# A transposing DMA for the tokens, a fold made of transposes and two VectorE steps, and values and tokens moved to GpSimd's queue

### What is the reference?

```python
def quant4(x):
    ma = max(max(abs(x), axis=-1), 1e-6)
    return clip(round(x / ma * 7), -8, 7) * ma / 7

def attention(x, Wqkv, b, U, Wo):          # x: 1 x 4096 x 256, 16 heads of 16
    proj = quant4(x) @ ternary(Wqkv).T + b
    q = proj.reshape(B, N, h, dk).transpose(0, 2, 1, 3)
    k = v = proj.reshape(B, h, N, dk)
    q, k = rotary(q), rotary(k)
    ql, kl = q @ U, k @ U
    y = softmax(ql @ kl.T / sqrt(dk)) @ v
    return quant4(y) @ ternary(Wo).T

x = layernorm(x + attention(x, ...))
h = silu((x @ w1.T) * s1) * ((x @ w2.T) * s2)      # 256 -> 1024
h = gelu((h @ h1.T) * sh1); h = gelu((h @ h2.T) * sh2)
out = layernorm(x + (h @ w3.T) * s3)
```

### What does the change do?

The tokens of groups 1 to 7 are turned by a transposing DMA on SyncE's queue instead of by eight TensorE transposes and a VectorE copy out of PSUM; PR waits for that DMA. The step FO turns the whole accumulator with four transposes, VectorE copies the odd strips out of PSUM and adds the even ones to them, and normalises from SBUF. The stores of the values and the loads of the tokens of groups 3 to 7 go from SyncE's queue to GpSimd's, ahead of the weights. `SETUP_AT`, `VECTOR_AT` and the order of SyncE's queue are new: there are no XT steps for groups 1 to 7, and the others stand at other units. What is left out below declares the new tile and semaphores, and hands the old PSUM view to a fallback path.

```diff
--- before.py
+++ after.py
@@ -62,23 +62,22 @@
 BANKS_BEFORE = (7, 0, 1, 2, 3, 4, 5, 2, 5, 7)
 FEW = 4
 FIRST_PARTS = ((0, 4), (4, 8), (8, 16))
-SETUP_AT = {0: (KT_, 1, 0), 1: (KD, 2, 0), 2: (KD, 3, 0), 3: (XT, 0, 1), 4: (PR, 0, 1), 5: (PR, 1, 1), 9: (KT_, 0, 1),
-            10: (Q0, 1, OWN), 11: (KT_, 1, 1), 13: (XT, 0, 2), 14: (PR, 0, 2), 15: (PR, 1, 2), 17: (QT_, 0, OWN),
-            18: (KT_, 0, 2), 19: (QG, 0, OWN), 20: (QS, 0, OWN), 21: (FO, 0, 0), 24: (KT_, 1, 2), 26: (XT, 0, 3),
-            27: (PR, 0, 3), 28: (PR, 1, 3), 32: (KT_, 0, 3), 34: (FO, 0, 1), 36: (KT_, 1, 3), 38: (QT_, 1, OWN),
-            40: (QG, 1, OWN), 43: (XT, 0, 4), 44: (QS, 1, OWN), 45: (PR, 0, 4), 46: (PR, 1, 4), 50: (KT_, 0, 4),
-            52: (KT_, 1, 4), 53: (FO, 0, 2), 56: (XT, 0, 5), 58: (PR, 0, 5), 59: (PR, 1, 5), 62: (KT_, 0, 5),
-            66: (KT_, 1, 5), 71: (XT, 0, 6), 73: (FO, 0, 3), 74: (WS, 0, 0), 76: (PR, 0, 6), 77: (PR, 1, 6),
-            82: (KT_, 0, 6), 85: (KT_, 1, 6), 86: (XT, 0, 7), 88: (WT, 0, 0), 89: (FO, 0, 4), 90: (PR, 0, 7),
-            91: (PR, 1, 7), 98: (KT_, 0, 7), 101: (FO, 0, 5), 102: (KT_, 1, 7), 117: (FO, 0, 6)}
-VECTOR_AT = {0: [(QUANTISED, 1, 0)], 5: [(ROTATE, 1, 0)], 8: [(ROTATE, 1, 1)], 10: [(QUANTISE, 2, 0)],
-             13: [(QUERIES, 0, 0)], 15: [(ROTATE, 2, 0)], 20: [(ROTATE, 2, 1)], 23: [(QUANTISE, 3, 0)],
-             29: [(ROTATE, 3, 0)], 33: [(ROTATE, 3, 1)], 34: [(QUERIES, 0, 1)], 39: [(QUANTISE, 4, 0)],
-             47: [(ROTATE, 4, 0)], 48: [(ROTATE, 4, 1)], 52: [(QUANTISE, 5, 0)], 56: [(WSUMS, 0, 0)],
-             61: [(ROTATE, 5, 0), (ROTATE, 5, 1)], 66: [(QUANTISE, 6, 0)], 78: [(ROTATE, 6, 0)], 79: [(ROTATE, 6, 1)],
-             81: [(QUANTISE, 7, 0)], 92: [(ROTATE, 7, 0)], 98: [(ROTATE, 7, 1)]}
-
-DIRECT_AFTER = {5: 2, 8: 3}
+SETUP_AT = {0: (KT_, 1, 0), 1: (KD, 2, 0), 2: (Q0, 1, OWN), 3: (KD, 3, 0), 4: (PR, 0, 1), 5: (PR, 1, 1), 7: (KT_, 0, 1),
+            10: (KT_, 1, 1), 13: (QT_, 0, OWN), 15: (QG, 0, OWN), 16: (PR, 0, 2), 17: (PR, 1, 2), 18: (QS, 0, OWN),
+            20: (KT_, 0, 2), 26: (FO, 0, 0), 29: (KT_, 1, 2), 31: (PR, 0, 3), 32: (PR, 1, 3), 33: (FO, 0, 1),
+            36: (KT_, 0, 3), 39: (QT_, 1, OWN), 43: (KT_, 1, 3), 44: (QG, 1, OWN), 45: (QS, 1, OWN), 47: (PR, 0, 4),
+            48: (PR, 1, 4), 52: (KT_, 0, 4), 56: (FO, 0, 2), 61: (KT_, 1, 4), 64: (PR, 0, 5), 65: (PR, 1, 5),
+            69: (KT_, 0, 5), 72: (KT_, 1, 5), 76: (WS, 0, 0), 78: (FO, 0, 3), 79: (PR, 0, 6), 80: (PR, 1, 6),
+            83: (KT_, 0, 6), 87: (WT, 0, 0), 89: (FO, 0, 4), 91: (KT_, 1, 6), 94: (PR, 0, 7), 96: (PR, 1, 7),
+            100: (FO, 0, 5), 102: (KT_, 0, 7), 106: (KT_, 1, 7), 116: (FO, 0, 6)}
+VECTOR_AT = {0: [(QUANTISED, 1, 0)], 5: [(ROTATE, 1, 0)], 8: [(ROTATE, 1, 1)], 9: [(QUERIES, 0, 0)], 12: [(QUANTISE, 2, 0)],
+             17: [(ROTATE, 2, 0)], 20: [(QUANTISE, 3, 0)], 28: [(ROTATE, 2, 1)], 32: [(ROTATE, 3, 0)],
+             35: [(QUERIES, 0, 1)], 36: [(ROTATE, 3, 1)], 38: [(QUANTISE, 4, 0)], 48: [(ROTATE, 4, 0)],
+             55: [(QUANTISE, 5, 0)], 57: [(ROTATE, 4, 1)], 61: [(WSUMS, 0, 0)], 65: [(ROTATE, 5, 0)], 68: [(ROTATE, 5, 1)],
+             73: [(QUANTISE, 6, 0)], 82: [(ROTATE, 6, 0), (ROTATE, 6, 1)], 86: [(QUANTISE, 7, 0)], 96: [(ROTATE, 7, 0)],
+             97: [(ROTATE, 7, 1)]}
+
+DIRECT_AFTER = {8: 3, 5: 2}
 ORDER = BEFORE + [SETUP_AT[_u] for _u in sorted(SETUP_AT)] + [(FO, 0, G - 1)]
 USE = {_v: _k for _k, _v in enumerate(ORDER)}
 assert len(USE) == len(ORDER)
...
@@ -354,7 +357,7 @@
             if g == OWN:
                 v.wait_ge(own_in, 16)
             else:
-                v.wait_ge(x_in[g % 2], 16 * (g // 2 + 1))
+                v.wait_ge((x_in if g < 3 else x_later)[g % 2], 16 * (g // 2 + 1 if g < 3 else (g - 1) // 2))
             s.did(v.tensor_reduce(m[:, 0, :], src, AX.X, ALU.max, apply_absolute_value=True))
             s.settle()
             maxima(v, s, m)
@@ -369,8 +372,11 @@
         def round_tokens(v, g):
             k = TURN[g] % 2
             v.wait_ge(x_used, TURN[g] + 1)
-            if two_turns_before(g) is not None:
-                v.wait_ge(setup_full, USE[XT, 0, two_turns_before(g)] + 1)
+            before = two_turns_before(g)
+            if before in (OWN, 0):
+                v.wait_ge(setup_full, USE[XT, 0, before] + 1)
+            elif before is not None:
+                v.wait_ge(turned_in, 16 * before)
             v.tensor_scalar(qb[:, k, :, :], xq[:, k, :, :], ROUND, -ROUND, ALU.add, ALU.add).then_inc(q_ready, 1)
             v.wait_ge(q_ready, TURN[g] + 1)
 
@@ -490,7 +496,10 @@
                     for c in range(DC):
                         ins = pe.transpose(turned[:, k * DC + c, :], qb[:, TURN[g] % 2, k, c * P:(c + 1) * P], identb[:, :])
             elif what == PR:
-                pe.wait_ge(qT_saved, TURN[g] + 1)
+                if g in (OWN, 0):
+                    pe.wait_ge(qT_saved, TURN[g] + 1)
+                else:
+                    pe.wait_ge(turned_in, 16 * g)
                 for k in range(2):
                     for c in range(DC):
                         ins = pe.matmul(bank[:, k * D:(k + 1) * D], qTb[:, TURN[g] % 2, (2 * i + k) * DC + c, :], sgn[:, 0, c, :],
@@ -544,8 +553,7 @@
             elif what == FO:
                 pe.wait_ge(acc_saved, g + 2)
                 for t in range(TQ):
-                    ins = pe.matmul(folded[:, t, :, :].rearrange("p e f -> p (e f)"), accS[:, t * P:(t + 1) * P], fold[:, :],
-                                    start=True, stop=True)
+                    ins = pe.transpose(bank[:, t * P:(t + 1) * P], accS[:, t * P:(t + 1) * P], ident[:, :])
             ins.then_inc(setup_full, 1)
 
         def setup_act(act, what, i, g):
@@ -583,9 +591,6 @@
                 return
             v.wait_ge(setup_full, use + 1)
             if what == XT:
-                k = TURN[g] % 2
-                v.wait_ge(setup_full, USE[PR, 1, two_turns_before(g)] + 1)
-                v.tensor_copy(qTb[:, k, :, :].rearrange("p a b -> p (a b)"), bank.bitcast(BF16)).then_inc(qT_saved, 1)
                 v.wait_ge(qT_saved, TURN[g] + 1)
                 v.nop().then_inc(setup_read, 1)
             elif what == PR:
@@ -635,10 +640,15 @@
                 ternary_save_dve(v, 1, bank)
                 v.nop().then_inc(setup_read, 1)
             elif what == FO:
-                normalise_dve(v, s, g)
-                v.nop().then_inc(setup_read, 1)
-
-        def normalise_dve(v, s, g):
+
+                strips = bank.rearrange("p (t o e f) -> p t o e f", t=TQ, o=2, e=GH)
+                v.tensor_copy(both[:, :, :, :], strips[:, :, 1, :, 0:VW]).then_inc(odd_read, 1)
+                v.wait_ge(odd_read, g + 1)
+                v.tensor_tensor(both[:, :, :, :], strips[:, :, 0, :, 0:VW], both[:, :, :, :], ALU.add).then_inc(setup_read, 1)
+                v.wait_ge(setup_read, reads(use))
+                normalise_dve(v, s, g, both)
+
+        def normalise_dve(v, s, g, folded):
 
             s.did(v.reciprocal(rl[:, :, :], folded[:, :, :, DK]))
             s.settle()
...
@@ -690,6 +700,12 @@
             eng.wait_ge(q_out[i], 48)
             load_query_rows(eng, slice(max(2, 4 * i), 4 * i + 4), q_in[i])
 
+        def turn_tokens(eng, g):
+            k = TURN[g] % 2
+            eng.wait_ge(q_ready, TURN[g] + 1)
+            eng.wait_ge(setup_full, USE[PR, 1, two_turns_before(g)] + 1)
+            eng.dma_start_transpose(qTb[:, k, :, :], qb[:, k, :, :].rearrange("p t d -> p (t d)")).then_inc(turned_in, 16)
+
         def store_values(eng, g):
             eng.wait_ge(proj_saved, rotations(g, 1))
             n = TQ * H * VW
@@ -700,7 +716,8 @@
         def load_x(eng, g):
             if g >= 2:
                 eng.wait_ge(x_used, TURN[g - 2] + 1)
-            eng.dma_start(xg[:, g % 2, :, :], x_rows[:, g * TQ:(g + 1) * TQ, :]).then_inc(x_in[g % 2], 16)
+            eng.dma_start(xg[:, g % 2, :, :], x_rows[:, g * TQ:(g + 1) * TQ, :]).then_inc(
+                (x_in if g < 3 else x_later)[g % 2], 16)
 
 
 
...
@@ -1233,37 +1250,47 @@
             sp.dma_start(W[1][:, :, :], a["Wo"].rearrange("(c p) d -> p c d", p=P)).then_inc(W_in[1], 16)
             load_x(sp, 2)
             store_keys(sp, 0, 1)
+            turn_tokens(sp, 1)
             load_keys(sp, 0, 1)
             store_direct_keys(sp)
-            store_values(sp, 0)
-            load_x(sp, 3)
-            for i in range(2):
-                store_keys(sp, 1, i)
-                load_keys(sp, 1, i)
-            store_values(sp, 1)
+            store_keys(sp, 1, 0)
+            load_keys(sp, 1, 0)
+            store_keys(sp, 1, 1)
+            turn_tokens(sp, 2)
+            load_keys(sp, 1, 1)
+            store_queries(sp, 0)
             store_keys(sp, 2, 0)
+            load_queries(sp, 0)
             load_keys(sp, 2, 0)
-            store_queries(sp, 0)
-            load_queries(sp, 0)
+            turn_tokens(sp, 3)
             store_keys(sp, 2, 1)
             load_keys(sp, 2, 1)
```

(54 more changed lines are left out.)

### What does the profiler show before the change?

How to read it: one execution, slowest core, us unless ns; L and a number is a source line. 1 busy time by engine, 2 the same in 40 slices (tenths; PEclk the granted TensorE clock), 3 DMA queues, 4 the chain that set the end, 5 groups by cost and what they waited for, 6 DMA issues and landing times.

```text
span 399.9 us, 6321 instructions; the slowest of 8 cores (393.5 to 399.9 us)
## 1 busy us (share of the span) xinstructions
PE 364.5 (91%) x2351; PEld 169.7 (42%) x2352; DVE 234.0 (59%) x526; ACT 280.4 (70%) x331; POOL 15.3 (4%) x35
## 2 busy tenths in 40 slices
PE   1769997999999999999999999999945999999993
PEld 1444332333332323323323333223223788888883
DVE  4686278765596386752493524006579695775435
ACT  2436996679999999999899899999932541211230
POOL 2000000000000000000000000410050000000000
PEclk9985999899999999999999999999976999999999
DMA  6701836625575648829405802999279000000001
GB/s 171 197 2 30 172 101 150 161 81 140 132 210 138 197 87 185 181 70 188 117 2 147 173 1 62 181 310 306 93 208 329 4 1 2 0 0 0 2 3 56
DMA packets 29934, 45.88 MB, mean 115 GB/s; under 512 B 2687, under 2 KB 20942, under 8 KB 29898
## 3 DMA queue, kind: packets, MB, share of 16 engines
q1 hardware_dynamic: 26010, 33.16, 34.6%
q0 software_dynamic: 3216, 11.67, 9.8%
q10 hardware_dynamic: 672, 0.59, 0.6%
HBM read 30.91 MB, written 14.45 MB: 113 GB/s over the span
## 4 chain that ended last, share of the span: by engine, by line
PE 68%; DVE 15%; DMA 9%; issue 3%; ACT 2%; POOL 1%; SPq 0%; DVEq 0%; POOLq 0%
PE PS L718 23%; PE PS L710 16%; PE PS L903 15%; DMA h_r<-in_mlp 6%; PE PS L886 4%; DVE bits L808 3%; PE PS L505 2%; PE PS L547 2%; PE PS L496 2%; DMA KSD<-khl 2%; PE PS L515 2%; DVE TP L380 1%; PE PS L491 1%; DMA mask<-in_mask 1%; DMA W<-in_Wqkv 1%
## 5 line engine op out<-in xcount | busy, mean ns | idle before, releaser
L762 ACT ACTIVATE PB<-PS 128x1024 f32<-128x1024 f32 x256 | 239.6, 1071 | 18.6 <-PE PS L710 17.8
L718 PE MATMUL PS<-PB,values 128*17 128x512 f32 x1024 | 136.5, 605 | 1.7 <-ACT PB L762 0.9
L710 PE MATMUL PS<-QSL,KSL 49*128 49x512 f32 x512 | 100.9, 465 | 1.8 <-ACT PB L762 1.7
L710 PEld LDWEIGHTS PS<-QSL,KSL 49*128 49x128 f32 x512 | 41.9, 188 | 118.1 <-ACT PB L762 115.0
L951 ACT ACTIVATE hf_r<-PS,s 128x512 f32<-128x512 f32 x16 | 10.8, 689 | 45.9 <-PE PS L903 45.9
L718 PEld LDWEIGHTS PS<-PB,values 128*17 128x17 f32 x1024 | 17.1, 95 | 36.9 <-issue 30.6
L903 PE MATMUL PS<-hidden_b_r,h_r 128*128 128x512 f32 x128 | 29.3, 390 | 0.0
L903 PE MATMUL PS<-hidden_a_r,h_r 128*128 128x512 f32 x128 | 29.2, 389 | 0.0
L808 DVE TENSOR_TENSOR bits<-bits,h_r 128x512 int32<-128x512 int32 x32 | 22.1, 689 | 7.9 <-DMA h_r<-in_mlp 5.6
L903 PEld LDWEIGHTS PS<-hidden_a_r,h_r 128*128 128x128 f32 x128 | 24.0, 188 | 5.0
L903 PEld LDWEIGHTS PS<-hidden_b_r,h_r 128*128 128x128 f32 x128 | 24.0, 188 | 5.1
(11 more groups left out here) (156 smaller groups left out, 302.1 us busy)
## 6 DMA issues: line engine op xcount, KB each, us to landing
h_r<-in_mlp POOLq DMA_DIRECT2D x16, 512.0 KB, 14.2
KSD<-khl SPq DMA_DIRECT2D x30, 256.0 KB
KSL<-KSD SPq DMA_DIRECT2D x30, 256.0 KB, 5.0
VSD<-values SPq DMA_DIRECT2D x8, 544.0 KB, 8.1
xg<-in_x SPq DMA_DIRECT2D x8, 512.0 KB, 7.4
KSL<-KSD SPq DMA_DIRECT2D x30, 128.0 KB, 5.6
w_r<-in_mlp POOLq DMA_DIRECT2D x6, 512.0 KB, 10.2
QSD<-qhl SPq DMA_DIRECT2D x4, 256.0 KB
```

The lines of the kernel that those rows point to most:

```text
L710: ins = pe.matmul(PS[:, 2 * slot + e, :], KSL[r, key_slot, kt % 16 * P:(kt % 16 + 1) * P], QSL[r, g, :], start=True, stop=True, tile_posit ...
L718: ins = pe.matmul(ACC[i * 32:i * 32 + VW, :], V17[:, TQ * g + 2 * e + odd, unit, :], probs[odd][:, e * QW:(e + 1) * QW], start=unit == 0, ...
L762: act.activation(PB[:, pair % RING, :], PS[:, slot:slot + 2, :].rearrange("p a b -> p (a b)"), ACT.Exp).then_inc(probs_ready, 1)
```

### How fast was the old version?

| | |
|---|---|
| time, median of 3 runs | 402.76 us (402.41 to 404.29) |
| the profiled execution's own time | 401.82 us |
| its span, slowest core | 399.9 us (cores: 393.5 to 399.9) |
| busy: TensorE matmul / ScalarE / VectorE | 364.5 (91%) / 280.4 (70%) / 234.0 (59%) us |
| exponentials, line 762 | 256 of 1071 ns |
| sums, line 718; scores, line 710 | 136.5 us; 100.9 us busy |
| DMA | 45.88 MB, mean 115 GB/s |
| chain that ended last | PE 68%, DVE 15%, DMA 9%, issue 3% |

### What was expected?

TensorE and ScalarE were taken as nearly full in the stream, its end set by VectorE's weight wait and checks. -6.5 + 7.4 - 4 + 0.3 = -2.8 us, raised to a 4 us gain: 399.0 us, range 391 to 407.

### Faster or slower?

The edit saved 1.4% of the run time.

The changed kernel takes 397.05 us (median; kernel before 402.76 us). The ratio is 0.9856, with a 95% interval of 0.9828 to 0.9885, so about 5.7 us or 1.4% less. One of its five executions took 433.88 us, with the cores of one die at a granted clock of 0.81 to 0.83; the ratio compares executions without such a die.

A forecast was written before the change was run, and what follows sets the result against it.

The forecast's parts named there:

- what sets the end: End of the stream: VectorE waits for the second MLP weights until 283.53, does 16 checks, copies the accumulator at 296.89.
- what a TensorE step is worth: Inside the stream: 7.2 us of TensorE transposes and folds removed, counted as 3.5 us because ScalarE has little spare.
- the early waits: Between 60 and 80 us, setup steps wait for each other; 3 us gained of the 6 that ScalarE idles.
- the store: SyncE's queue after the last key step: the store no longer shares it with loads of both halves, 2 us gained.
- less traffic beside the weights: Weight loads near the stream's end: values written earlier (0.56 MB at some 300 GB/s), near 2 us gained.
- the shift of the last key step: Late in the stream: last key step moves from unit 102 to 106, 4 x 1.85 = 7.4 us later.
- the last fold: Behind the last accumulator's copy: the extra copy and add cost 0.3 us.
- some of the early wait: Final adjustment for waits between 60 and 80 us: some worth more, taking the gain from 2.8 to 4 us.
- The risk that was named: Between quantising and projecting: transposing DMA takes longer than four units, TensorE stands still, weights come 7.4 us late; about 407 us.

### Why the prediction came out right in direction and size though several of its terms were wrong

The forecast was 399.0 us (391 to 407), faster with a chance of 0.58; measured were 397.05 us.

**The main cause, as measured.** The change takes 9.1 us out of the stream of exponentials (median of the cores, 259.5 to 250.4 us), and TensorE's work accounts for nearly all. Within the stream TensorE is busy 6.9 us less (253.1 to 246.2) and idle 1.3 us less (5.9 to 4.6; medians, which don't add up exactly). With only the tokens turned by TensorE again the stream is 5.4 us longer and the kernel takes 403.07 us; with only the old fold it is 2.8 us longer and the kernel takes 402.12 us. That is 8.2 of the 9.1 us. But the end of attention is set by VectorE, which waits for the second set of MLP weights and then checks them and takes a maximum for 13.3 us before it copies the last accumulator. These weights come 4.1 us earlier (281.8 to 277.7 us), the copy comes 4.1 us earlier (295.1 to 291.0), and the kernel gains 5.7 us. Without those checks the same two kernels take 398.41 and 387.42 us, 11.0 us apart, and their copies 8.3.

**Right: what sets the end.** The prediction said that VectorE's wait for the weights and its 16 checks set the end of the stream, and took the end from there and not from TensorE or ScalarE. Leaving out the checks gave the changed kernel 8.6 us by the ratios, and its copy came 9.2 us earlier.

**Mis-sized: what a TensorE step is worth.** The prediction counted 3.5 us of gain for 7.2 us of TensorE steps, because ScalarE had only 2.3 us spare in 40. Its own row says otherwise: 2.3 in 40 are 15 us in a stream of 259.5, twice the steps. The runs say that a step counted in full: the seven folds in the stream, 7 x 0.42 = 2.9 us of TensorE, were worth 2.8 us, and the seven token turns, 7 x 0.62 = 4.3 us, were worth 4.3 us on the cores whose clock stayed up, and 5.4 on the median of all. TensorE was at 40.00 of 40 us busy, ScalarE at 37.71. The reading that would have been right is of the whole stream: its 256 exponentials, one every 0.93 us, are 238 us of ScalarE, and the stream took 259.5 us, so that by this estimate up to 21 us could be won. That room is now nearly used where it is easiest to win: from 80 to 260 us ScalarE was busy 170.94 of 180 us before and 177.10 after, so most of the 12 us still left lie ahead of 80 us.

**Too high: the early waits.** The prediction added 3 us for waits removed between 60 and 80 us, where ScalarE idled 6.3. ScalarE did get 3.2 us more done there (medians, 14.55 to 17.79), but that is not a term by itself: with the new places and the tokens turned by TensorE it is 15.54, 1.0 us more than before. The whole stream agrees: that kernel's is 255.8 us, and with the fold's 2.8 us added, 258.6, which is 0.9 us less than before. So places and queues by themselves are worth about 1 us, by adding two separate runs; the rest of the 3 us came with the token turns taken out, and so counts them a second time.

**The clock** was left out of the prediction. Between 60 and 80 us the granted TensorE clock was 1.00, all at 2.4 GHz, on every core after the change; before it was so on four cores, and 0.83 or 0.91 on the others. On one of these TensorE, with 0.54 us of work between 68 and 70 us, went on at 0.63 and 0.52, so at 1.2 GHz for most of 4 us:

```profile
core 6: us, PE busy (x) PEld busy (x) DVE busy (x) ACT busy (x) POOL busy (x), PEclk, DMA share, GB/s
...
68.00:70.00 2.00, 0.54 (x4) 0.21 (x2) 1.93 (x5) 1.02 (x1) 0.00 (x0) 1.00 0.52 140
70.00:72.00 2.00, 2.00 (x14) 0.46 (x12) 1.93 (x6) 1.02 (x1) 0.00 (x0) 0.63 0.35 129
72.00:74.00 2.00, 2.00 (x10) 0.69 (x7) 0.28 (x1) 0.56 (x1) 0.00 (x0) 0.52 0.29 92
74.00:76.00 2.00, 2.00 (x16) 0.57 (x14) 1.32 (x3) 1.50 (x3) 0.00 (x0) 1.00 1.10 181
```

The stream of the four cores at 1.00 took 258.8 us (median), that of the other four 261.3. With the tokens turned by TensorE again four cores fell to 0.91, and it was 254.7 and 256.8 us. So the clock is about 1 us of the 9.1 by the median, told from a comparison of cores and not from a run of its own.

**Wrong: the store.** The prediction gave 2 us to the last key store, as its queue no longer held the loads of both halves. From the last key step to the request for weights it took 8.9 us before and 9.5 after. The queue before, on the slowest core, shows why there was nothing to win: the stores stood ahead of all loads.

```profile
239.26 9.53 SPq L653 DMA_DIRECT2D KSD<-khl  x4
248.89 7.68 SPq L658 DMA_DIRECT2D KSL<-KSD  x8
256.61 0.44 SPq L696 DMA_DIRECT2D VSD<-values  x1
```

The new order puts a load, which waits for its own store to land, ahead of the last store:

```profile
242.23 3.97 SPq L668 DMA_DIRECT2D KSL<-KSD  x4
246.25 1.20 SPq L663 DMA_DIRECT2D KSD<-khl  x2
251.82 1.77 SPq L668 DMA_DIRECT2D KSL<-KSD  x4
```

On this core and two more that load took 2.49 to 4.06 us to issue and not 1.77, and the store went out 0.7 to 2.3 us late. On the other five cores the store was not held up, and still the request came 7.4 us after VectorE had split the last keys, against 6.8 before (medians). That the load just ahead of the store slows its landing fits this, but isn't shown.

**Right, and a bit small: less traffic beside the weights.** 2 us were forecast. From the request to the first check it took 28.3 us before and 25.7 after (medians of the cores), 2.6 us less. Before, key loads of both halves and the last values were issued from 248.89 to 257.05 us, around the request at 255.41; now one half's keys are, and the values went out earlier on GpSimd's queue. No run changed this alone. In the run with all new operations in the old units, where the loads of both halves again come last but the values had gone out, it is 26.6 us.

**Too high: the shift of the last key step** from unit 102 to 106, priced at 7.4 us of the end. With the last two key steps moved back by four units and nothing else, the last one ran 5.7 us earlier, the weights were asked for 4.2 us earlier and the last copy came 4.8 us earlier; the kernel took 394.40 us, 2.3 us less by the ratios. In that kernel the last key step stands in unit 102 as before the change, and runs 7.7 us earlier than it did (244.0 to 236.4), so this much the stream had won by then, where the prediction had 6.5.

**How the sum came out near.** At the last key step the sum had +0.9 us (-6.5 + 7.4), measured were -2.0 (244.0 to 242.1). Both errors there lie on the same side. The store had -2 and measured +0.6, the weights' flight had -2 and measured -2.6, the last fold had +0.3 and measured -0.2. So the forecast was 2.9 us too late at the key step and 2.6 us too early at the store, and that these two cancel is luck. The last step of the forecast, from -2.8 to -4 us for "some of the early wait", had no number behind it, and the waits were worth less and not more.

**Wrong in sign, small: the last fold.** Forecast were 0.3 us more. On the slowest cores, from the last copy to the first transpose of the Wo projection it took 5.17 us before (296.89 to 302.06) and 4.93 after (292.71 to 297.64): the fold itself went from 1.89 to 1.09 us.

**The risk that was named**, that TensorE stands still for a transposing DMA that is late, at about 407 us, is real. With all new operations in the old units, and with my order of SyncE's queue, the kernel took 416.01 us: TensorE stood 5.79 us in one piece for tokens that a transposing DMA had yet to bring, because that DMA went out 6.1 us after its tokens were ready, behind a load that waited for a store. In the changed kernel the seven transposes land 3.1 to 8.8 us after they are issued, median 6.5, and TensorE waits 1.05 us for one of them. The Trainium skill says in "Advanced Engine Details and Errata", section "X-Bar Transpose (TRN2)", that such DMAs are as fast as regular ones. By the time from issue to landing this trace has them somewhat slower: 6.5 us against 5.2 us for plain loads of 256 KB of keys, both medians. Their bandwidth wasn't measured here.

**Not settled.** The kernel gains 5.7 us with the copy 4.1 us earlier. From the copy to the end of the same core it took 102.9 us before and 102.4 after (medians), so 0.5 us lie there, of which the fold's 0.24 were traced. The rest is the difference between the slowest core over several executions and the median core of one. The runs with TensorE's token turn and with the old fold lost 6.6 and 4.1 us by their ratios, while their copies came 4.7 and 2.5 us later and 0.4 us in each lay behind the copy.

### What carries over to other kernels?

Before a step is priced, find what waits last at the end of its stage: here TensorE and ScalarE finished 9.5 us earlier and then stood idle, because a load asked for behind a moved step, and 13.3 us of VectorE's work behind that load, ended the stage. When work is taken from an engine that is at 40 of 40 us busy, count it in full as long as the next engine has room, and take that room over the whole stretch in which the steps stand (here 9.1 us between 80 and 260 us before the change, 2.9 after), and not as a discount because that engine is nearly full too. A transposing DMA takes a step off TensorE at the price of latency and of a place in an in-order queue: place it so that nothing ahead of it waits for something else, that nothing urgent stands behind its own wait, and that it goes out far enough ahead of its reader.

### What did the runs show of the hardware?

The transposing DMA of 128 x 1024 bf16 (256 KB) from SBUF to SBUF held SyncE's sequencer for 1.26 to 1.38 us in five of seven cases, for 2.05 and 3.75 us in the others, and landed in 3.1 to 8.8 us beside other traffic. It moves its data in small packets: those under 512 B rose from 2687 in the kernel before to 10079, about 1056 for each of the seven if all of the rise is theirs; plain key loads of 256 KB landed in a median of 5.2 us beside it, 5.0 before. Eight fp32 matmuls of 128 x 128 with 34 moving columns took 1.08 us at full clock and four fp32 transposes with 128 columns 0.66 us, so that here the number of instructions counted for more than their width. With the granted clock at 0.50, after the idle time ahead of the last copy, the same eight matmuls took 1.89 us and the four transposes 1.09 us.
